# Identity products, chunk sums and early patch gathers in a vision tokenizer, attention and expert kernel

### Which function is being tuned?

```python
def tokenizer(x):                                   # 14x14 patches, 6x6 grid, 3x3 windows
    pe = conv_general_dilated(x, conv_w, (14, 14), 'VALID')
    red = pe's mean over each 3x3 window;  win = the 9 patches of each window
    q = ln(red) @ la_wq;  k, v = ln(win) @ la_wkv   # 8 heads
    local = red + softmax(q*scale . k) v @ la_proj_w + la_proj_b
    ... # a class token attends over the 4 local tokens; patch_out = local @ mod_w + mod_b
    return concatenate([patch_out, cls_out])        # 128 x 5 x 256

h = tokenizer(x)
h = layernorm(h + attention(h, Wq, Wk, Wv, rel_emb))   # 16 heads, 5 tokens
gate = softmax(h @ Wg + bg)                             # 8 experts
y = relu(h @ W1[e] + b1[e]) @ W2[e] + b2[e]             # top 2 of 8, softmax of their scores
h = layernorm(h + weighted sum of the two y)
```

### What does the change do?

The counts of identity products fall: at the begin from 12 and 16 to 5 and 12, between the products of the gate from 6 and 4 to 2 and 2, and the batch of 4 after the last product of the gate goes. The turned convolution weights are signalled and summed chunk by chunk (five sums of 256 columns) instead of in one sum of 1280 columns behind the last chunk. GpSimd gathers patches 0, 1 and 2 before it widens two bias vectors, instead of patch 0 alone.

```diff
-        WARM_GATE = (6, 4, 4)
+        WARM_GATE = (2, 2)
-        WARM_START = 12
-        WARM_SPLIT = 16
+        WARM_START = 5
+        WARM_SPLIT = 12
...
                 for h in range(KC):
                     last = nc.tensor.transpose(psum[0:K, k, h * P:(h + 1) * P],
                                                conv_raw[:, h, START[k] * PS:START[k] * PS + K], ident[:])
-            last.then_inc(conv_w_turned, 1)
+                last.then_inc(conv_w_turned, 1)
             keep_warm(WARM_SPLIT, RESULT_BANK[1])
...
             keep_warm(WARM_GATE[1], GATE_WARM_BANK)
             score_gate(4)
-            keep_warm(WARM_GATE[2], GATE_WARM_BANK)
             pe.wait_ge(xt_split, T)
...
-            gather_patches(0)
+            for t in range(CS):
+                gather_patches(t)
             pool.wait_ge(cols_copied, 1)
             for k in range(KC):
                 last = nc.gpsimd.tensor_copy(kvb_wide[:, k, :], kvb_cols[:, k:k + 1].broadcast_to([P, P]))
...
             for s in range(STEPS):
-                if s + 1 < NT:
+                if CS <= s + 1 < NT:
                     gather_patches(s + 1)
...
-            dve.wait_ge(conv_w_turned, 1)
-            link(V.tensor_reduce(conv_mean[0:K, 0, :], psum[0:K, 0:NK, 0:C], AX_X, ALU.add))
+            for k in range(NK):
+                dve.wait_ge(conv_w_turned, k + 1)
+                link(V.tensor_reduce(conv_mean[0:K, 0, k:k + 1], psum[0:K, k, 0:C], AX_X, ALU.add))
             settle()
```

### Where does the old version spend its time?

How to read it: one execution, slowest core, us unless ns; L and a number is a source line. 1 busy time by engine, 2 the same in 40 slices (tenths; PEclk the granted TensorE clock), 3 DMA queues, 4 the chain that set the end, 5 groups by cost and what they waited for, 6 DMA issues and landing times.

```text
span 361.8 us, 6971 instructions
## 1 busy us (share of the span) xinstructions
PE 338.3 (93%) x2287; PEld 301.3 (83%) x2287; DVE 268.9 (74%) x594; ACT 187.6 (52%) x476; POOL 166.3 (46%) x212
## 2 busy tenths in 40 slices
PE   8899999999999999999698898899989999999894
PEld 8798998989888897989455565799988999999794
DVE  1832263787748774785999899858788999998986
ACT  1555655555555565555445223443524776677541
POOL 5542236454645538549510000645652344445854
PEclk9999999999999999999999999999999999999998
DMA  7990041469992000042000007001247375584232
GB/s 283 414 263 4 1 164 49 191 208 226 319 364 89 3 0 3 0 152 82 1 2 1 0 0 235 0 15 38 73 116 251 118 236 200 158 278 147 58 89 72
DMA packets 30574, 44.34 MB, mean 123 GB/s; under 512 B 3944, under 2 KB 25296, under 8 KB 30544
## 3 DMA queue, kind: packets, MB, share of 16 engines
q1 hardware_dynamic: 29584, 41.31, 35.0%
q0 software_dynamic: 960, 2.64, 2.4%
HBM read 33.90 MB, written 10.04 MB: 121 GB/s over the span
## 4 chain that ended last, share of the span: by engine, by line
PE 55%; DVE 26%; issue 6%; ACT 4%; POOL 4%; DMA 2%; SPq 1%; DVEq 1%; ACTq 0%; POOLq 0%
PE psum L1110 15%; PE psum L1025 15%; PE psum L1009 4%; PE psum L1289 4%; PE psum L1274 3%; DVE h_hi L2186 3%; PE psum L1249 3%; PE psum L1062 3%; DVE h_lo L2188 3%; PE psum L1235 2%; DMA rows_in<-in_L_tok_ga_ln_kv_b_dram 2%; DVE att_raw L1781 2%; DVE w_lo L2171 2%; DVE att_prod L525 2%; PE psum L953 1%
## 5 line engine op out<-in xcount | busy, mean ns | idle before, releaser
L1672 DVE TENSOR_TENSOR patch_lo<-psum,patch_hi 126x384 fp32r<-126x384 f32 x72 | 31.9, 485 | 57.2 <-ACT patch_hi L697 57.1
L1025 PE MATMUL psum<-conv_hi,patch_hi 126*128 126x258 f32 x180 | 54.0, 300 | 0.0
L1574 POOL TENSOR_TENSOR w_lo<-w_raw,w_hi 128x512 fp32r<-128x512 f32 x23 | 31.4, 1366 | 45.0 <-ACT w_hi L855 39.9
L1025 PE MATMUL psum<-conv_hi,patch_lo 126*128 126x258 f32 x180 | 51.2, 284 | 0.0
L1025 PE MATMUL psum<-conv_lo,patch_hi 126*128 126x258 f32 x180 | 50.9, 283 | 0.0
L1472 POOL TENSOR_TENSOR redsum<-redsum,cen 128x258 f32<-128x258 f32 x32 | 23.7, 739 | 58.3 <-ACT cen L707 58.1
L1462 POOL TENSOR_TENSOR rs<-ve,minus_half 128x1 f32<-128x1 f32 x15 | 13.6, 906 | 53.3 <-DVE ve L1688 53.1
L736 ACT ACTIVATE kv<-psum 128x512 f32<-128x512 f32 x36 | 21.5, 598 | 25.0 <-PE psum L1110 25.0
L707 ACT ACTIVATE cen<-psum 128x258 f32<-128x258 f32 x36 | 13.9, 387 | 39.4 <-PE psum L1025 39.4
L1025 PEld LDWEIGHTS psum<-conv_lo,patch_hi 126*128 126x128 f32 x180 | 34.2, 190 | 0.0
L1025 PEld LDWEIGHTS psum<-conv_hi,patch_hi 126*128 126x128 f32 x180 | 34.1, 189 | 0.0
(11 more groups left out here) (345 smaller groups left out, 1015.3 us busy)
## 6 DMA issues: line engine op xcount, KB each, us to landing
w_raw<-in_L_ffn_W_dram SPq DMA_DIRECT2D x14, 1024.0 KB, 5.5
lines<-in_x_dram SPq DMA_DIRECT2D x6, 1764.0 KB, 8.9
x_rows<-zeros SPq DMA_DIRECT2D x1, 3770.0 KB, 21.3
y_rows<-zeros SPq DMA_DIRECT2D x1, 3072.0 KB, 23.8
x_block<-x_rows SPq DMA_DIRECT2D x6, 260.0 KB, 4.8
y_rows<-y_block SPq DMA_DIRECT2D x4, 256.0 KB, 6.1
out_dram<-h SPq DMA_DIRECT2D x5, 128.0 KB, 1.7
conv_raw<-in_L_tok_conv_w_dram SPq DMA_DIRECT2D x1, 588.0 KB, 3.7
```

What stands on the lines that cost most here:

```text
L1025: last = nc.tensor.matmul(dst, p, w, start=(m == 0), stop=(m == len(passes) - 1))
L1574: nc.gpsimd.tensor_tensor(lo(u), raw, hi(u).bitcast(F32), ALU.subtract).then_inc(pool_lo_done, 1)
L1672: V.tensor_tensor(patch_lo[0:K, t % 2, a:b, :], psum[0:K, PATCH_BANK[(2 * t + g) % 3], 0:(b - a) * P].rearrange("p (k t) -> p k t", t=P), ...
```

### What were the times without the change?

| what | value |
|---|---|
| median of the runs | 363.44 us |
| profiled execution, its own time | 363.71 us |
| its span in the trace | 361.8 us |
| TensorE busy | 338.3 us (93%) |
| VectorE busy | 268.9 us (74%) |
| ScalarE busy | 187.6 us (52%) |
| GpSimd busy | 166.3 us (46%) |
| granted TensorE clock, mean | 0.997 of full speed |
| chain that ended last | TensorE 55%, VectorE 26%, issue 6%, ScalarE 4%, GpSimd 4%, DMA 2% |

### What was predicted before the run?

The prediction took the begin to be bound by the image's lines and the second patch, and the gate by identity products on the chain. Gains of 0.3 and 1.3 us sum to 1.6, some 0.2 perhaps lost: 362.0 us, 361.3 to 363.3.

### Did it help?

The edit hardly moved the run time (-0.4%).

The changed kernel takes 362.56 us (median of 19 runs, 361.66 to 364.63) against 364.04 us (19 runs, 363.14 to 365.69): ratio 0.996, 95% interval 0.9949 to 0.9972. The profiled execution took 362.85 us, its span is 361.1 us.

What follows compares the result with a forecast made beforehand.

Steps and rivals of the forecast that it cites:

- 1.3 us at the gate: Gate: 12 of its 20 identity passes on the chain go, 0.96 + 0.50 = 1.46 us, less a tenth.
- 0.3 at the begin: Begin: the first convolution waits for the low parts of patch 0, done at 13.30, instead of starting at 13.57 us.
- the second patch waits behind two widened vectors: Begin: TensorE waits 0.98 us for it, to 13.05; gathered right after the first, it is there by about 11.9.
- fewer products and sums by chunk gain nothing by themselves: Begin: the convolution weights are centred earlier but were ready before the patches anyway, so no gain from this alone.
- the tenth taken off for ScalarE: Gate: ScalarE's copies of the tokens become the wait, which lowers the gain from 1.46 to 1.3 us.
- TensorE will just wait longer for the choice: Behind the gate: the last batch stood before the hidden products, off the chain to the choice; no gain counted for it.
- The 0.2 us set aside for the dense expert: Dense expert: some 0.2 us of the gain may be lost where VectorE, not TensorE, leads.
- The way to the other side: Begin: TensorE, idle about 2 us, starts convolutions at lower speed; 3 us or more, ending near 364.9; slower has 0.09.

### Why was the prediction right in the time and wrong in its parts?

The time was right: 362.0 us were predicted (361.3 to 363.3), 362.56 measured, a gain of 1.48 us where the sum had 1.6 less 0.2. The sum had 1.3 us at the gate and 0.3 at the begin. Measured, the begin gave most and the gate alone nothing: two errors offset each other, and that the total came out is luck.

**The main cause is the begin.** With the begin's change alone (fewer identity products there, sums chunk by chunk, three early gathers) the kernel took 0.9977 of the time before (0.9959 to 0.9994), about 0.8 us less; with the gate's change alone (fewer identity products at the gate) 1.0005 (0.999 to 1.0021), nothing that can be told from noise. In the traces of three kernels with the old begin (the kernel before, and two with the gate changed) the first convolution started at 13.57, 14.71 and 13.67 us, mean 13.98; in those of five with the changed one at 13.50, 12.78, 13.38, 13.42 and 12.24, mean 13.06. All that follows is shifted by as much: first convolution to gate is 217.9 to 218.2 us in each of these traces. A trace is one execution, and within each group they lie over 1 us apart, so the 0.9 us between the means is an estimate. The other 0.6 to 0.7 us of the whole gain are not shown to come from the gate: the intervals of the begin alone and of the whole change (0.9949 to 0.9972) overlap.

**The begin was sized at 0.3 us from one execution.** The mechanism was named rightly (the second patch waits behind two widened vectors), but the term was read off a trace in which the weights came early, turned by 7.1 us. In another trace with the same begin they were turned by 8.5 us, since the identity products ahead of them ran longer at TensorE's lower rate. Then ScalarE's copy of the columns, which stands behind its five splits of the weights and behind TensorE's turn of these columns (over at 12.16), slipped to 12.19 us, and with it the widened vectors, the second patch and the first convolution, to 14.71 us. With the shorter batch the weights were turned by 7.0 to 7.1 us in all five traces, and the early gathers take the second patch off that chain: the term was 0.9 us by the mean of the traces, 0.8 by the runs. What comes last then is often TensorE's own second batch of identity products: where it ran to 11.3 or 11.4 us, in three traces, the first convolution started at 13.38 to 13.50, and where it ran to 10.2 us, in two, at 12.24 and 12.78.

**That fewer products and sums by chunk gain nothing by themselves held** within the interval: with them alone the kernel took 0.9997 (0.9979 to 1.0014). But with the early gathers alone it took 1.0002 (0.9986 to 1.0019), although the prediction gave them all of the begin. By the one trace of each, either part leaves the other's wait: the gathers alone leave VectorE's split of the late weights last (to 12.4 us), and the counts alone leave TensorE idle for 1.48 us ahead of the second patch, with the clock at half behind it in the one trace. How often each happens was not counted, and the intervals leave up to 0.2% to either part, so the split of the 0.8 us stays open.

**The gate was sized at 1.3 us and gave 1.0 us to the logits (the gate's scores), 0.57 to the choice of the experts, and nothing to the end by itself.** The first step off was the tenth taken off for ScalarE: 12 passes fewer should give 1.46 us, but TensorE then waited for ScalarE's copy of the fourth token, which ended at 236.45 us, 0.05 ahead of TensorE's product with it, and 1.01 us were left. The second is a collision that no step had: the subtraction of the maximum reads two operands in SBUF, now came 0.03 us behind the start of a GpSimd copy, and took 0.65 us instead of 0.21. With the copies moved ahead of a memset it took 0.21 again and the choice came 0.44 us sooner behind the logits. The Trainium skill, SBUF — State Buffer, section "SBUF: two separate sides", has the port pair of VectorE and GpSimd as an exclusive lock, which a VectorE operation with two SBUF inputs meets only against a GpSimd operation that reads SBUF; the trace agrees: the subtraction was held off by the copy (0.65 us), while another VectorE operation with two inputs in SBUF, at 237.51 us, ran beside GpSimd's memset in 0.21 us.

**"TensorE will just wait longer for the choice" is the step that failed.** With the gate's change alone it waited 1.40 us, and in that trace the granted clock stood at 0.66 and then 0.50 of full speed (1.2 GHz) from 246 to 250 us. The two groups of products there took 2.46 + 2.69 us instead of the 1.86 + 1.79 of the kernel before: 1.5 us, more than the gate had won. Of 11 executions of that kernel 8 had a mean clock below 0.9955 and took 363.94 to 365.04 us; the other three took 363.35 to 363.45, some 0.5 us less than the median of the kernel before (363.96), of whose 30 executions none had a low clock. By these three executions the gate's 0.57 us reach the end where the clock does not fall. With five identity products put into the idle stretch none of 12 had a low clock, and the time was 0.999 (0.9976 to 1.0003). Put into the changed kernel they took the low clocks from 4 of 12 to none, and the median from 362.82 to 362.38 us, with overlapping intervals. The Trainium skill, TensorE: Matmul & The Clock Gate, Part 1, has the clock set by how busy TensorE has been recently; these runs agree as far as the filling goes, with 0 low clocks in 24 executions.

The idle stretch does not decide it alone: it is there with 1.40 us in three more traces (the changed kernel twice, and once with twelve identity products first at its begin), and their clock stayed at 1.00 behind it. What decides between the executions stays open. In the changed kernel the cost at the end is not shown either: in the first comparison the 11 executions with a low clock have a median of 362.56 us, the 8 others 362.61.

**The 0.2 us set aside for the dense expert were not lost in the pair of traces.** From the choice to the end it is 118.4 us before and 118.3 after. But over all eleven traces this stretch is 118.2 to 119.3 us, and 119.3 belongs to a trace without a fall of the clock (the gate's change with the idle stretch filled), so one trace cannot size such a term.

**The way to the other side** named in the prediction, the first convolutions at the lower speed, did not come in the traces of the changed kernel, where TensorE is idle for 0.63 us ahead of them. It came in the trace with the counts cut and the early gathers left out (clock 0.50 from 13 to 15 us), behind an idle stretch of 1.48 us, and cost 1.2 us where the prediction had 3 or more. Two traces with the old begin have an idle stretch of 1.48 and 1.49 us at the same place and no fall. A like fall came at the gate, where the prediction did not look.

### What carries over to other kernels?

Identity products, whose result nothing reads and which look like pure cost on the chain, may be what keeps TensorE's clock up a few microseconds later: when they go, look for the idle stretch that they leave, and try products there, where TensorE waits anyway. A mean clock listed for each execution shows such falls, which a single trace can miss. A begin with loads and with TensorE below its full rate differs here from execution to execution by a microsecond and more, so one trace sizes a term of it badly; compare several traces, or take the chain that would be last if each of its inputs came late. Where two waits end close together, removing one of them can leave the time where it was: each part of the begin alone changed it by less than its interval of about 0.2%, the whole begin by 0.23%.

### What did the runs show of the hardware?

The column of the granted clock reads 1.00 from 0 to 12 us in all traces where it was read, although the first ten to twenty-four passes took 184 to 250 ns each and those of the second batch in the kernel before 117: at the begin the rate has to be read from the passes. The same 24 passes of the same first batch took 4.41, 4.78, 4.82, 5.30 and 5.49 us in five traces; the Trainium skill, TensorE: Matmul & The Clock Gate, Part 1, calls the rise of the clock "run-variable", and these traces agree. The lines of the image landed at 9.15 to 10.57 us in traces whose loads are the same.
